# The first attention's normalised rows are all made at its beginning, and GpSimd's weight splits are moved to other places

## The chip, the cores and the metric

The kernel runs on the 8 cores of one Trainium2 chip. The batch is divided: each core has 16 of 128 sequences (1024 rows of 128 numbers) and all weights, and the cores exchange nothing. The metric is the device time in microseconds of the slowest core. A core has five engines with queues of their own, which wait for each other by semaphores alone: PE (TensorE, matmuls and transposes into PSUM), DVE (VectorE), ACT (ScalarE), POOL (GpSimd) and SP (SyncE, which issues DMAs here).

## What is computed

Four blocks in a row, each on the layer norm of x and added to x times a tanh gate:

```python
x = x + jnp.tanh(g_xattn[0]) * _L0_xattn_ref(_layernorm(x, axis=-1), ctx_1024, ctx_1024, ...)
x = x + jnp.tanh(g_ffn[0]) * _L0_ffn_ref(_layernorm(x, axis=-1), ...)
x = x + jnp.tanh(g_xattn[1]) * _L1_xattn_ref(_layernorm(x, axis=-1), ctx_1024, mask_BxS2_bf1, ...)
x = x + jnp.tanh(g_ffn[1]) * _L1_ffn_ref(_layernorm(x, axis=-1), ...)
```

The first attention, which is changed most, has 16 heads of 8 numbers:

```python
qh, kh, vh = heads(q @ Wq.T + bq), heads(k @ Wk.T + bk), heads(v @ Wv.T + bv)
scores = jnp.einsum('bhqd,bhkd->bhqk', qh, kh) / jnp.sqrt(jnp.asarray(Dh, qh.dtype))
attn = jax.nn.softmax(scores, axis=-1)
out = jnp.einsum('bhqk,bhkd->bhqd', attn, vh)
```

The first experts: a sigmoid score for each of 32 experts in 8 groups; the 4 best groups and in them the 8 best experts are weighed by their scores over their sum; each expert is `(silu(x @ wg.T) * (x @ wu.T)) @ wd.T` with 64 hidden numbers, and a shared one is added.

## The kernel before

Each of the four blocks is a function with a block of its own (`attention_0`, `experts_0`, `attention_1`, `experts_1`): every engine has a written out list of instructions in it, and at its end all engines wait for each other. The order on an engine is the order of the code; no scheduler changes it.

**High and low parts.** Large products are made of three: a number is split into a part rounded to the matmul's type (`_hi`) and the rest (`_lo`), and hi x hi, hi x lo and lo x hi are added. Weights come by DMA into a staging buffer and are split there: `weights_high(k)` (ACT) rounds, `weights_low(k)` (POOL) subtracts. The first experts' weights (`w_moe0`) are five chunks of 1280 columns, staged in two halves of one buffer in turn, so SP may load chunk k only when the low part of chunk k-2 is there (`w_split`). The second attention's weights (`w_attn`) are four chunks of 1024, for which POOL does both parts (`attention_parts(k)`), and it splits the transposed context as well (`context_parts`). All of this is done in the first attention, though only chunk 0 to 4 of `w_moe0` are used in the stage after it, and the others two stages later.

**The first attention.** The rows of a core are 8 tiles of 128, in 4 pairs. The loop over pairs i is pipelined: in pass i, PE scores pair i, transposes the probabilities of pair i-1 (`turn`), weighs the values and multiplies the heads out. A pair has two halves t. DVE takes maxima of the scores out of PSUM (`softmax_top`, L524), subtracts them (`softmax_shift`, L528), sums the exponentials (`denominators`, L534 and L536), adds the result to x (`update`) and normalises the rows of the pair after next (`normalize_pair`, L114); ACT makes the exponentials and copies out of PSUM, and masks queries and keys; POOL multiplies the probabilities by the reciprocal sums (`normalize`, L465), which PE's transposes wait for. In the last pass DVE also makes the layer norm for the first experts: variance (L67 to L75), its reciprocal root by a guess (L92) and three steps, z (L114). After it PE turns z, and makes the router's logits; DVE compares the group scores (`score_groups`, L182 and L183) and finds the weights.

```python
for i in range(N):            # POOL, in attention_0
    normalize(i)
    weights_low(i)
    if i < N - 1:
        attention_parts(i + 1)
weights_low(N)
```

**The first experts.** 34 steps g (2 groups of 512 rows, 17 pairs of experts each). In step g PE makes gate and up, spreads the weights, and multiplies out (`down_product`) the hidden numbers of step g - 4. In between, ACT applies silu, DVE multiplies twice, ACT makes `hidden_hi` and POOL `hidden_lo` (L917), in rings of five buffers. `down_product(g)` waits for `hidden_lo` of its step. POOL has nothing else to do there:

```python
for g in range(STEPS - 2):    # POOL, in experts_0
    pool.wait_ge(hidden_hi_ready, g + 1)
    pool.tensor_tensor(hidden_lo[:, g % RING, :], hidden[:, g % RING, :], hidden_hi[:, g % RING, :].bitcast(F32),
                       ALU.subtract).then_inc(hidden_lo_ready, 1)
```

## Time and profile before

| | |
|---|---|
| median of 3 runs | 367.94 us (367.6 to 368.61) |
| the profiled execution | 368.11 us |
| its span on the slowest core, core 2 | 366.3 us |
| spans of the eight cores | 363.8 to 366.3 us |
| first attention, 0 to 84.6 us | PE busy 51.81, DVE 64.25, ACT 49.01, POOL 51.94 us |
| first experts, 84.6 to 177.6 us | PE 89.68, DVE 65.65, ACT 47.25, POOL 41.71 us |
| second attention, 177.6 to 268.7 us | PE 81.86, DVE 70.33, ACT 51.59, POOL 46.26 us |
| second experts, 268.7 to 366.3 us | PE 91.80, DVE 77.37, ACT 69.58, POOL 0 us |

The times of a timeline are counted from the first instruction of the span. An instruction's time includes the time in which it holds the engine without getting on; what it waited for before its start stands as idle time ahead of it, with who released it. The granted clock of PE is 1.00 at 2.4 GHz and 0.50 at 1.2 GHz, and a stretch shows the mean.

### The profile page before, as it was taken

How to read it: one execution, taken by the hardware profiler on the slowest of the kernel's cores; microseconds unless marked ns; L12 is line 12 of the kernel's file. 1: busy time of each engine (PE TensorE's matmuls, PEld its weight loads, DVE VectorE, ACT ScalarE, POOL GpSimd, SP SyncE). 2: the span in 40 equal slices, each digit the busy share in tenths (PEclk: the TensorE clock that was granted, in tenths of full speed). 3: DMA queues.
4: the chain of work that ended last, by engine and by line, in shares of the span. 5: the costliest groups of instructions: out<-in, count | busy, mean ns of one | idle time of the engine just before them, and what ended most of it. 6: DMA issues, size and time to landing. Idle time of an engine off the chain costs nothing. (4 is left out here: it accounts for less than half of the span.)

```text
span 366.3 us, 7111 instructions; the slowest of 8 cores (363.8 to 366.3 us)
## 1 busy us (share of the span) xinstructions
PE 315.2 (86%) x2682; PEld 253.6 (69%) x2682; DVE 277.6 (76%) x563; ACT 217.4 (59%) x372; POOL 139.9 (38%) x105
## 2 busy tenths in 40 slices
PE   1658986467999999999999989989699999999994
PEld 1446765445787778767777877968578787887882
DVE  2498879896858965874398966989749898877876
ACT  2677783641575455355548273755668778777770
POOL 3379875360454564454145695718000000000000
PEclk9989999586999999999999999999899999999999
DMA  4820422000000000000320212300026000810000
GB/s 129 291 77 11 130 73 73 0 0 4 0 0 0 3 1 0 2 0 1 87 89 2 61 57 67 112 2 2 4 21 210 2 0 3 194 37 30 2 1 29
DMA packets 7570, 16.51 MB, mean 45 GB/s; under 512 B 2016, under 2 KB 2656, under 8 KB 7536
## 3 DMA queue, kind: packets, MB, share of 16 engines
q1 hardware_dynamic: 5952, 11.80, 11.1%
q0 software_dynamic: 1152, 4.19, 3.9%
q8 instruction: 21, 0.34, 0.4%
q10 hardware_dynamic: 432, 0.07, 0.1%
q14 instruction: 13, 0.11, 0.1%
HBM read 15.50 MB, written 0.56 MB: 44 GB/s over the span
## 5 line engine op out<-in xcount | busy, mean ns | idle before, releaser
L917 POOL TENSOR_TENSOR e_hidden_lo<-e_hidden,e_hidden_hi 128x512 fp32r<-128x512 f32 x32 | 41.7, 1303 | 53.1 <-ACT e_hidden_hi L930 52.9
L1624 DVE TENSOR_TENSOR e_hidden_lo<-e_active,e_hidden_hi 128x512 fp32r<-128x512 f32 x64 | 43.6, 690 | 13.1 <-ACT e_hidden_hi L1584 11.4
L1593 ACT ACTIVATE e_active<-work,b_sb 128x512 f32<-128x512 f32 x48 | 32.8, 687 | 13.8 <-PE work L1739 13.0
L995 DVE TENSOR_TENSOR e_raised<-e_up,e_gated 128x512 f32<-128x512 f32 (+1 forms) x34 | 23.4, 689 | 22.5 <-PE e_up L845 17.0
L940 ACT ACTIVATE e_gated<-e_gate 128x512 f32<-128x512 f32 (+1 forms) x34 | 20.2, 594 | 25.7 <-PE e_gate L845 25.7
L930 ACT ACTIVATE e_hidden_hi<-e_hidden 128x512 fp32r<-128x512 f32 x34 | 21.3, 628 | 19.4 <-DVE e_hidden L977 19.2
L1584 ACT ACTIVATE e_hidden_hi<-e_active 128x512 fp32r<-128x512 f32 x48 | 29.8, 621 | 0.0
L1283 ACT ACTIVATE a_probs<-a_probs 128x1024 f32<-128x1024 f32 x8 | 8.5, 1061 | 22.5 <-DVE a_probs L1169 22.5
L977 DVE TENSOR_TENSOR e_hidden<-e_spread,e_raised 128x512 f32<-128x512 f32 x32 | 21.8, 680 | 0.0
L719 PE MATMUL a_scores<-a_kz,a_qm 128*128 128x256 f32 x64 | 18.9, 447 | 3.2 <-ACT a_qm L614 3.2
L465 POOL TENSOR_TENSOR a_probs<-a_probs,a_rden 128x1024 f32<-128x1024 f32 x8 | 15.1, 1903 | 14.7 <-DVE a_rden L536 14.6
L1737 PE MATMUL work<-zT_hi,w_hi 128*128 128x512 f32 x48 | 19.5, 406 | 0.1
L843 PE MATMUL e_gate<-zT_hi,w_hi 128*128 128x512 f32 (+1 forms) x34 | 14.6, 431 | 5.4 <-PEq L378 5.4
L1738 PE MATMUL work<-zT_lo,w_hi 128*128 128x512 f32 x48 | 19.0, 396 | 0.0
L1739 PE MATMUL work<-zT_hi,w_lo 128*128 128x512 f32 x48 | 19.0, 396 | 0.0
L1136 POOL TENSOR_TENSOR w_lo<-a_staging,w_hi 128x1024 fp32r<-128x1024 f32 x6 | 14.3, 2391 | 10.5 <-issue 10.5
L719 PEld LDWEIGHTS a_scores<-a_kz,a_qm 128*128 128x128 f32 x64 | 14.0, 231 | 6.1 <-ACT a_qm L614 3.9
L1117 POOL TENSOR_TENSOR a_probs<-a_probs,a_rden 128x512 f32<-128x512 f32 x14 | 14.2, 1044 | 3.2 <-DVE a_rden L1176 3.2
L470 POOL TENSOR_TENSOR w_lo<-a_staging,w_hi 128x1280 fp32r<-128x1280 f32 x5 | 14.7, 2940 | 0.0
L870 PE MATMUL e_spread<-weightsT,pick 128*128 128x512 f32 x32 | 13.3, 414 | 1.4 <-DVE e_hidden L977 1.4
L860 PE MATMUL late<-e_hidden_hi,w_hi 128*128 128x512 f32 (+1 forms) x34 | 13.9, 409 | 0.3 <-DVE e_hidden_lo L1036 0.2
L844 PE MATMUL e_gate<-zT_lo,w_hi 128*128 128x512 f32 (+1 forms) x34 | 13.8, 407 | 0.0
(268 smaller groups left out, 993.1 us busy)
## 6 DMA issues: line engine op xcount, KB each, us to landing
a_staging<-in_w_moe POOLq DMA_DIRECT2D x8, 512.0 KB, 4.3
e_spread<-f_rows SPq DMA_DIRECT2D x16, 256.0 KB, 7.3
a_staging<-in_w_moe SPq DMA_DIRECT2D x5, 640.0 KB, 7.2
fa_q<-in_w_attn SPq DMA_DIRECT2D x4, 512.0 KB, 8.1
out<-x_sb SPq DMA_DIRECT2D x2, 256.0 KB, 2.1
x_sb<-in_x SPq DMA_DIRECT2D x1, 384.0 KB, 7.6
ctxT_sb<-in_ctxT SPq DMA_DIRECT2D x1, 384.0 KB, 7.6
a_v_in<-in_v_in SPq DMA_DIRECT2D x1, 320.0 KB, 8.3
```

The lines of the kernel that those rows point to most:

```text
L719: last = pe.matmul(scores[:, t, half, :, b, :], q, kz[:, 2 * t + b, :, :], start=True, stop=True)
L917: pool.tensor_tensor(hidden_lo[:, g % RING, :], hidden[:, g % RING, :], hidden_hi[:, g % RING, :].bitcast(F32), ALU.subtract).then_inc(hid ...
L930: act.activation(hidden_hi[:, g % RING, :], hidden[:, g % RING, :], ACT.Copy, bias=0.0).then_inc(hidden_hi_ready, 1)
L940: act.activation(gated[0:m, g % 2, :], gate[0:m, g % 2, :], ACT.Silu, bias=0.0).then_inc(gated_ready, 1)
L977: dve.tensor_tensor(hidden[:, g % RING, :], spread[:, j % 2, :], raised[:, g % 2, :], ALU.mult).then_inc(hidden_ready, 1)
L995: dve.tensor_tensor(raised[0:m, g % 2, :], up[0:m, g % 2, :], gated[0:m, g % 2, :], ALU.mult).then_inc(raised_ready, 1)
L1584: act.activation(hidden_hi[:, g % RING, :], active[:, g % 4, :], ACT.Copy, bias=0.0).then_inc(hi_ready, 1)
L1593: act.activation(active[:, q % 4, :], up_bank(q), ACT.Gelu, bias=s.b1[:, q:q + 1]).then_inc(active_ready, 1)
L1624: dve.tensor_tensor(lo, active[:, g % 4, :], hi.bitcast(F32), ALU.subtract).then_inc(lo_ready, 1)
L1737: pe.matmul(up_bank(q), w_hi, z_hi, start=True, stop=False)
L1738: pe.matmul(up_bank(q), w_hi, z_lo, start=False, stop=False)
L1739: pe.matmul(up_bank(q), w_lo, z_hi, start=False, stop=True).then_inc(s.up_mm, 1)
```

## The change

All z of the first attention are made ahead of the loop: `z` gets 8 tiles instead of 2, and `normalize_pair` of pairs 1 to 3 stands behind the statistics of all tiles. POOL's work is put elsewhere: `context_parts` from the beginning to the end of pass 1; in the last pass the split of chunk 3 stands ahead of the product by the reciprocal sums and waits for the third variance; chunk 4's split goes into the first experts, in halves behind steps 4 and 6, and so do chunks 2 and 3 of `w_attn`, in halves behind steps 14 to 17. For that, the even half of the staging buffer (`kept_staging`) lives on through the experts. ACT makes the high part of chunk 3 one pass earlier, behind that of chunk 2; at its end it waits for the loads of `w_attn`, so that POOL need not. PE waits for the two halves of chunk 4 at steps 7 and 12 of `down_product`.

```diff
         bv, bq_masked = sb("bv", [P, D]), sb("bq_masked", [P, 4])
-        z, zT = sb("z", [P, 2, D]), sb("zT", [P, 2 * P])
+        z, zT = sb("z", [P, NT, D]), sb("zT", [P, 2 * P])
         qm, kz = sb("qm", [P, 4, 4, S]), sb("kz", [P, 4, 4, S])
...
         heads = sb("heads", [P, 2, 2, 2, S])
-        staging = sb("staging", [P, 2, CHUNK0])
+        staging = [s.kept_staging, sb("staging", [P, CHUNK0])]
         mask_rows = sb("mask_rows", [NT, P], U8)
...
             for k in range(2):
-                sp.dma_start(staging[:, k, :], a["w_moe0"][:, k * CHUNK0:(k + 1) * CHUNK0]).then_inc(w_loaded[k], 16)
+                sp.dma_start(staging[k][:, :], a["w_moe0"][:, k * CHUNK0:(k + 1) * CHUNK0]).then_inc(w_loaded[k], 16)
             for k in range(2, 4):
...
                 sp.wait_ge(w_split, k - 1)
-                sp.dma_start(staging[:, k % 2, :], a["w_moe0"][:, k * CHUNK0:(k + 1) * CHUNK0]).then_inc(w_loaded[k % 2], 16)
+                sp.dma_start(staging[k % 2][:, :], a["w_moe0"][:, k * CHUNK0:(k + 1) * CHUNK0]).then_inc(w_loaded[k % 2], 16)
 
...
             pool.memset(s.weightsT[:, :, :].bitcast(F32), 0.0)
             pool.memset(s.mask_add[:, :].bitcast(F32), 0.0)
             pool.drain()
-            context_parts()
             constants()
             attention_parts(0)
             for i in range(N):
+                if i == N - 1:
+                    pool.wait_ge(s.ln.variance_ready, 3)
+                    weights_low(i)
                 normalize(i)
-                weights_low(i)
                 if i < N - 1:
-                    attention_parts(i + 1)
-            weights_low(N)
+                    weights_low(i)
+                if i == 0:
+                    attention_parts(1)
+                if i == 1:
+                    context_parts()
 
         @block.vector
         def _(dve):
...
             def normalize_pair(k):
-                if k > 0:
-                    dve.wait_ge(zT_mm, k)
-                s.ln.normalized(dve, z, 2 * k, 2).then_inc(z_ready, 1)
+                s.ln.normalized(dve, z[:, 2 * k:2 * k + 2, :], 2 * k, 2).then_inc(z_ready, 1)
 
...
             s.ln.over_root(dve, 2, NT - 2, 1)
-            normalize_pair(1)
+            for k in range(1, N):
+                normalize_pair(k)
             dve.wait_ge(zeroed, 1)
...
                     f0.normalize(dve, 0)
-                if i + 2 < N:
-                    normalize_pair(i + 2)
                 denominators(i, 0)
...
                     keep_turned(i - 1, 1)
                 if i < N - 1:
                     weights_high(i)
-            weights_high(N - 1)
+                if i == N - 2:
+                    weights_high(N - 1)
             weights_high(N)
             f0.high_part(act, 0, front)
             f0.score(act, 0, front)
...
             act.wait_ge(gates, 1)
+            for k in range(2):
+                act.wait_ge(attn_loaded[k], 32)
 
...
                 for t in range(2):
-                    last = pe.transpose(early[:, t * P:(t + 1) * P], z[:, t, :], s.ident[:, :])
+                    last = pe.transpose(early[:, t * P:(t + 1) * P], z[:, 2 * k + t, :], s.ident[:, :])
                 last.then_inc(zT_mm, 1)
...
                     pe.wait_ge(hidden_lo_ready, g + 1)
                 else:
                     pe.wait_ge(last_lo_ready, g - STEPS + 3)
+                if g in (7, 12):
+                    pe.wait_ge(chunk_ready, 1 if g == 7 else 2)
                 if g == 0:
                     pe.wait_ge(attended_added, 1)
                 elif j == 0:
...
 
         @block.gpsimd
         def _(pool):
+            def weights_low(half):
+                c = slice(half * CHUNK0 // 2, (half + 1) * CHUNK0 // 2)
+                to = slice(4 * CHUNK0 + c.start, 4 * CHUNK0 + c.stop)
+                pool.tensor_tensor(s.w_lo[:, to], s.kept_staging[:, c], s.w_hi[:, to].bitcast(F32),
+                                   ALU.subtract).then_inc(chunk_ready, 1)
+
+            def attention_parts(k, half):
+                c = slice(half * 512, (half + 1) * 512)
+                to = slice(k * 1024 + c.start, k * 1024 + c.stop)
+                pool.tensor_copy(s.attn_hi[:, to], attn_staging[:, k % 2, c])
+                pool.drain()
+                pool.tensor_tensor(s.attn_lo[:, to], attn_staging[:, k % 2, c], s.attn_hi[:, to].bitcast(F32), ALU.subtract)
+
             for g in range(STEPS - 2):
                 pool.wait_ge(hidden_hi_ready, g + 1)
                 pool.tensor_tensor(hidden_lo[:, g % RING, :], hidden[:, g % RING, :], hidden_hi[:, g % RING, :].bitcast(F32),
                                    ALU.subtract).then_inc(hidden_lo_ready, 1)
+                if g in (4, 6):
+                    weights_low(g // 2 - 2)
+                if 14 <= g < 18:
+                    attention_parts(2 + (g - 14) // 2, g % 2)
 
         @block.scalar
         def _(act):
...
         s.late = ctx.enter_context(nc.psum_tensor("late", [P, 512], F32))
-        with nc.sbuf_tensor("pick0", [P, E0, I0], F32R) as s.pick0:
+        with nc.sbuf_tensor("pick0", [P, E0, I0], F32R) as s.pick0, nc.sbuf_tensor("kept_staging", [P, CHUNK0], F32) as s.kept_staging:
             attention_0(nc, s, a)
```

POOL in the last two passes of the first attention, in the kernel before (`w_lo` the low parts of the experts' weights, `attn` the second attention's, `a_probs` the probabilities):

```order
L470 TENSOR_TENSOR w_lo<-a_staging,w_hi 128x1280
L482 CAST attn_hi<-fa_q 128x1024
L484 TENSOR_TENSOR attn_lo<-fa_q,attn_hi 128x1024
L465 TENSOR_TENSOR a_probs<-a_probs,a_rden 128x1024 x2
L470 TENSOR_TENSOR w_lo<-a_staging,w_hi 128x1280
L482 CAST attn_hi<-fa_q 128x1024
L484 TENSOR_TENSOR attn_lo<-fa_q,attn_hi 128x1024
L465 TENSOR_TENSOR a_probs<-a_probs,a_rden 128x1024 x2
L470 TENSOR_TENSOR w_lo<-a_staging,w_hi 128x1280 x2
L378 UNCONDITIONAL_BRANCH
```

The same place in the changed kernel (`cT` the transposed context):

```order
L470 TENSOR_TENSOR w_lo<-a_staging,w_hi 128x1280
L475 CAST cT_hi<-ctxT_sb 128x1024
L477 TENSOR_TENSOR cT_lo<-ctxT_sb,cT_hi 128x1024
L465 TENSOR_TENSOR a_probs<-a_probs,a_rden 128x1024 x2
L470 TENSOR_TENSOR w_lo<-kept_staging,w_hi 128x1280
L470 TENSOR_TENSOR w_lo<-a_staging,w_hi 128x1280
L465 TENSOR_TENSOR a_probs<-a_probs,a_rden 128x1024 x2
L378 UNCONDITIONAL_BRANCH
```

The last two products are now the last instructions of the block; the split of chunk 3 has moved ahead of them, chunk 4's and two pieces of `attn` are gone, and the context has taken the place of one of these.

POOL at the first experts, in the kernel before, with the ends of the blocks around them:

```order
L378 UNCONDITIONAL_BRANCH
L913 UNCONDITIONAL_BRANCH
L917 TENSOR_TENSOR e_hidden_lo<-e_hidden,e_hidden_hi 128x512 x32
L805 UNCONDITIONAL_BRANCH
L1110 UNCONDITIONAL_BRANCH
```

And in the changed kernel, to the second of four halves:

```order
L938 TENSOR_TENSOR e_hidden_lo<-e_hidden,e_hidden_hi 128x512 x5
L926 TENSOR_TENSOR w_lo<-kept_staging,w_hi 128x640
L938 TENSOR_TENSOR e_hidden_lo<-e_hidden,e_hidden_hi 128x512 x2
L926 TENSOR_TENSOR w_lo<-kept_staging,w_hi 128x640
L938 TENSOR_TENSOR e_hidden_lo<-e_hidden,e_hidden_hi 128x512 x8
L932 CAST attn_hi<-fa_q 128x512
L934 TENSOR_TENSOR attn_lo<-fa_q,attn_hi 128x512
L938 TENSOR_TENSOR e_hidden_lo<-e_hidden,e_hidden_hi 128x512
L932 CAST attn_hi<-fa_q 128x512
L934 TENSOR_TENSOR attn_lo<-fa_q,attn_hi 128x512
```

The 32 low parts of hidden stand as before, with six pieces of weights between them.

DVE at the beginning of the loop, in the kernel before (`a_z` the normalised rows, `a_top` the maxima, `a_den` the sums):

```order
L86 RECIPROCAL ln_rstd<-ln_step 128x6
L114 TENSOR_SCALAR a_z<-x_sb,ln_mean,ln_rstd 128x128 x2
L524 TENSOR_REDUCE a_top<-a_scores 128x16
L528 TENSOR_TENSOR a_below_top<-a_scores,a_top 128x1024
L524 TENSOR_REDUCE a_top<-a_scores 128x16
L528 TENSOR_TENSOR a_below_top<-a_scores,a_top 128x1024
L114 TENSOR_SCALAR a_z<-x_sb,ln_mean,ln_rstd 128x128 x2
L534 TENSOR_REDUCE a_den<-a_probs 128x16
L536 RECIPROCAL a_rden<-a_den 128x16
```

And in the changed kernel:

```order
L86 RECIPROCAL ln_rstd<-ln_step 128x6
L114 TENSOR_SCALAR a_z<-x_sb,ln_mean,ln_rstd 128x128 x6
L528 TENSOR_REDUCE a_top<-a_scores 128x16
L532 TENSOR_TENSOR a_below_top<-a_scores,a_top 128x1024
L528 TENSOR_REDUCE a_top<-a_scores 128x16
L532 TENSOR_TENSOR a_below_top<-a_scores,a_top 128x1024
L538 TENSOR_REDUCE a_den<-a_probs 128x16
L540 RECIPROCAL a_rden<-a_den 128x16
```

The two tiles of z between the second subtraction and the first sum have moved ahead of the first maximum.

## Rows read from the trace of the kernel before

**Rows 1.** List of the cores: span and mean granted clock of TensorE.

```profile
core 2: 366.3 us, clock 0.967
```

**Rows 2.** Stretch by engine, first experts: busy time (instructions), clock, DMA share, GB/s.

```profile
84.60:177.60 93.00, 89.68 (x390) 68.66 (x391) 65.65 (x155) 47.25 (x83) 41.71 (x32) 0.97 0.00 1
```

**Rows 3.** Timeline, VectorE: start, duration, line, output and inputs, shapes.

```profile
13.66 0.60 DVE L114 TENSOR_SCALAR a_z<-x_sb,ln_mean,ln_rstd 128x128 f32<-128x128 f32 x2
...
22.08 2.62 DVE L114 TENSOR_SCALAR a_z<-x_sb,ln_mean,ln_rstd 128x128 f32<-128x128 f32 x2
```

**Rows 4.** Timeline, VectorE, last pair and end of the first attention.

```profile
56.29 0.56 DVE L67 TENSOR_TENSOR ln_mean<-ln_stats 128x4 f32<-128x4 f32 x1
56.77 1.06 DVE L68 TENSOR_TENSOR ln_rstd<-ln_stats 128x4 f32<-128x4 f32 x1
...
57.98 2.36 DVE L71 TENSOR_SCALAR ln_mean<-ln_mean 128x4 f32<-128x4 f32 x1
...
63.26 0.16 DVE L92 TENSOR_SCALAR ln_rstd<-ln_var 128x4 int32<-128x4 int32 x1
...
73.51 3.09 DVE L182 TENSOR_TENSOR larger<-f_groups 128x256 f32<-128x256 f32 x1
...
79.71 0.43 DVE L189 TENSOR_TENSOR equal<-equal,tri_sb 128x256 f32<-128x256 f32 x1
...
84.32 0.29 DVE L256 TENSOR_TENSOR f_masked<-f_masked,f_total 128x128 f32<-128x128 f32 x1 [0.42 <-issue]
```

**Rows 5.** Timeline, GpSimd, first attention.

```profile
22.18 2.44 POOL L484 TENSOR_TENSOR attn_lo<-fa_q,attn_hi 128x1024 fp32r<-128x1024 f32 x1 [0.15 <-issue]
...
53.92 2.91 POOL L470 TENSOR_TENSOR w_lo<-a_staging,w_hi 128x1280 fp32r<-128x1280 f32 x1
56.77 1.04 POOL L482 CAST attn_hi<-fa_q 128x1024 fp32r<-128x1024 f32 x1
57.96 2.36 POOL L484 TENSOR_TENSOR attn_lo<-fa_q,attn_hi 128x1024 fp32r<-128x1024 f32 x1
...
73.42 5.94 POOL L470 TENSOR_TENSOR w_lo<-a_staging,w_hi 128x1280 fp32r<-128x1280 f32 x2
```

**Rows 6.** Line L182 later in the program: ns (min/median/max), first and last start.

```profile
L182 DVE TENSOR_TENSOR larger<-f_logit x2: 425/426/426, 257.1 to 292.4; 128x256 f32<-128x256 f32 x2
```

**Rows 7.** Timeline, PE; idle time before and who ended it in brackets.

```profile
40.17 1.09 PE L729 MATMUL a_turned<-ident_sb,a_probs 128*128 128x128 f32 x8 [0.39 <-POOL a_probs L465]
...
60.59 0.97 PE L753 MATMUL late<-a_v_in,a_heads 128*64 128x64 f32 x16 [0.50 <-ACT a_heads L634]
67.06 1.12 PE L145 MATMUL a_scores<-ident_sb,z 128*128 128x128 f32 x4 [5.51 <-DVE z L114]
...
78.56 0.97 PE L753 MATMUL late<-a_v_in,a_heads 128*64 128x64 f32 x16 [0.50 <-ACT a_heads L634]
84.98 0.76 PE L843 MATMUL e_gate<-zT_hi,w_hi 128*128 128x512 f32 x1 [5.45 <-PEq L378]
```

**Rows 8.** Timeline, ScalarE, first attention.

```profile
24.44 1.07 ACT L628 ACTIVATE a_probs<-a_below_top 128x1024 f32<-128x1024 f32 x1
...
51.24 1.30 ACT L639 ACTIVATE w_hi<-a_staging 128x1280 fp32r<-128x1280 f32 x1
```

**Rows 9.** Stretches of 2 us, columns PE, PEld, DVE, ACT, POOL, clock, DMA, GB/s.

```profile
64.00:66.00 2.00, 0.00 (x0) 0.00 (x0) 1.40 (x9) 2.00 (x3) 0.00 (x0) 0.93 0.00 0
...
86.00:88.00 2.00, 2.00 (x7) 1.41 (x6) 1.39 (x11) 0.60 (x1) 0.00 (x0) 0.50 0.01 4
```

**Rows 10.** Timeline, VectorE, second step of the first experts.

```profile
90.92 0.69 DVE L995 TENSOR_TENSOR e_raised<-e_up,e_gated 128x512 f32<-128x512 f32 x1 [1.92 <-PE e_up L845]
```

**Rows 11.** Timeline, GpSimd, low parts of steps 14 and 18.

```profile
128.02 1.29 POOL L917 TENSOR_TENSOR e_hidden_lo<-e_hidden,e_hidden_hi 128x512 fp32r<-128x512 f32 x1 [0.41 <-ACT e_hidden_hi L930]
...
136.61 1.29 POOL L917 TENSOR_TENSOR e_hidden_lo<-e_hidden,e_hidden_hi 128x512 fp32r<-128x512 f32 x1 [1.01 <-ACT e_hidden_hi L930]
```

**Rows 12.** Timeline, PE, the product that uses the low part of step 18.

```profile
141.16 0.40 PE L860 MATMUL late<-e_hidden_hi,w_hi 128*128 128x512 f32 x1
```

More of the change, by code:

```diff
@@ L469, in weights_low @@
                 pool.wait_ge(w_hi_ready, k + 1)
-                pool.tensor_tensor(s.w_lo[:, c], staging[:, k % 2, :], s.w_hi[:, c].bitcast(F32), ALU.subtract).then_inc(w_split, 1)
+                pool.tensor_tensor(s.w_lo[:, c], staging[k % 2][:, :], s.w_hi[:, c].bitcast(F32), ALU.subtract).then_inc(w_split, 1)
             def context_parts():
@@ L638, in weights_high @@
                 act.wait_ge(w_loaded[k % 2], 16 * (k // 2 + 1))
-                act.activation(s.w_hi[:, k * CHUNK0:(k + 1) * CHUNK0], staging[:, k % 2, :], ACT.Copy, bias=0.0).then_inc(w_hi_ready, 1)
+                act.activation(s.w_hi[:, k * CHUNK0:(k + 1) * CHUNK0], staging[k % 2][:, :], ACT.Copy, bias=0.0).then_inc(w_hi_ready, 1)
             for dst, src in first_on_scalar:
@@ L826, in experts_0 @@
         yT_ready, y_mm, x_new, attended_added = sem("yT_ready"), sem("y_mm"), sem("x_new"), sem("attended_added")
+        chunk_ready = sem("chunk_ready")
+        attn_staging = fa.q[:, :, :].rearrange("p (u c) t -> p u (c t)", u=2)
         block = ctx.enter_context(nc.Block())
```

## The prediction

> **What bounds the kernel now.** I read the list of cores first: the slowest core spans 366.3 us [rows 1], and the profiled execution took 368.11 us, so 1.8 us lie outside the span. It stands 0.17 us above the median of the runs, 367.94 us. The chain of waits does not reach back to the stage that is changed, so I went on by stages. In the first experts PE is busy 89.68 of 93.00 us [rows 2]: that stage is bound by PE, and whatever makes PE start it earlier comes out at the end, since the stages after it hang on it by block ends alone. So two questions remain: how much earlier do the experts start, and how much longer do they take.
>
> Then the timeline of VectorE in the first attention, beside GpSimd's. Two tiles of z take 0.60 us there at the beginning, and 2.62 us in the loop [rows 3], with GpSimd's subtraction from 22.18 to 24.62 us beside them: they end when it ends. The same in the last pair, where three tiny instructions of the variance (four numbers a row) take 0.56, 1.06 and 2.36 us [rows 4], against GpSimd's instructions that end at 56.83, 57.81 and 60.32 us [rows 5]. The last and largest is the comparison of group scores: 79.71 - 73.51 = 6.20 us for two instructions and a drain [rows 4], beside two splits of w_lo of 5.94 us in all [rows 5]. The same two shapes take 0.43 us each without GpSimd [rows 6]. VectorE ends the block at 84.32 + 0.29 = 84.61 us, PE has nothing after 79.53 and starts the experts at 84.98 [rows 4, 7]. The end of the attention is VectorE's alone, and it stands behind GpSimd. The maximum and the subtraction, which read PSUM, fit in 63.26 - 60.34 = 2.9 us with the end of the variance [rows 4].
>
> **z of all pairs at the beginning.** Six tiles instead of two at 13.66 us cost 4 x 0.30 = 1.2 us, while VectorE would wait anyway for the first scores; GpSimd is idle there. Out of the loop go two pairs of 2.62 us. Little of it is on the path: the next sum waits for the exponential that ScalarE starts at 24.44 us, behind its masked queries [rows 8], and the pair after it repeats the pattern. What does come through is PE's wait of 0.39 us for GpSimd's product in front of the transposes at 40.17 us [rows 7]: the first sum of that pair is ready 2 us earlier. Against it stands the second split of w_hi that ScalarE now does at the end of pair 2: 1.30 us [rows 8] ahead of a copy of heads that an output product waits for. It delays PE's last scores by some 0.7 us (1.30 less the 0.39 and small waits, an estimate), and these have to be there only when the variance is done, so about 0.1 is left. Net gain 0.3 us; bounds -1.0 (the split wholly on the path) and 2.
>
> **The variance in the last pair.** It lost 0.40 + 0.90 + 2.20 = 3.5 us (the three rows, less 0.16 us each, which the guess takes on four numbers at 63.26 us [rows 4]). Now GpSimd has only the split of chunk 2 there, 2.91 us long as at 53.92 us [rows 5]; by the shift of 0.3 to 0.4 us it ends near 56.45, and the first instruction waits about 0.45 us for it. Then GpSimd waits itself, by the new wait on the third variance. Queued behind that wait are the split of chunk 3 and the last two products, for which nobody asks before the last exponential. The split runs beside maximum and subtraction and is 2.9 long; these take about 2.5 us (from the end of the third row at 60.34 to the guess at 63.26 are 2.9, some 0.4 of them still the variance), so the guess of the root meets the split's last 0.4 us. Gain 3.5 - 0.45 - 0.4 = 2.6 us; bounds 1.5 and 3.4.
>
> **The turn of z and the clock.** PE was idle from the outputs of pair 2, at 60.59 + 0.97 = 61.56 us, to 67.06 us [rows 7], and its granted clock fell from 1.00 to 0.50 only towards the end of that: from 64 to 66 us, with PE idle throughout, the mean is still 0.93 [rows 9]. The turn then took 1.12 us [rows 7]. With z ready 2.9 us earlier (67.06 - 2.9 = 64.2) and PE's outputs 0.3 later, PE is idle for 2.3 us, and over as much after 61.56 the trace shows the clock at 1.00; so the four transposes should take half: 0.5 us gained, bounds 0 and 0.6.
>
> **The comparison.** Nothing of GpSimd stands beside it now but the last product, which ends about when it starts, as before. Two times 0.43 us, pipelined, and a drain: 0.85 us for 6.20. Gain 5.35 us, bounds 3.4 (the product of 1.9 us overlaps it) and 5.4.
>
> Sum at the end of the attention: 0.3 + 2.6 + 0.5 + 5.35 = 8.75 us. VectorE ends near 75.9; PE's tail, which ended at 79.53, moves by the same 3.4 us and by the faster clock to about 75, so VectorE still ends last, by little.
>
> **The start of the experts.** PE was idle 5.45 us and starts at a clock of 0.50 [rows 7, 9]; VectorE's second product then waits 1.92 us for PE [rows 10]. With PE idle for only 1 to 2 us the clock should stay at 1.00 (2.4 GHz), and VectorE's own work fills that time. Gain 1.9 us, bounds 0 and 2.5.
>
> **The splits in the experts.** Moved here are chunk 4 of w_lo in two halves and chunks 2 and 3 of the attention's weights in four. A half of chunk 4 (about 1.5 us, half of 2.91) after steps 4 and 6 delays a low part of hidden by under 1 us, and PE takes it up a whole step later: nothing. The four other halves stand after four steps in a row. A whole piece is 1.19 us from the cast's start to the subtraction's, and 2.36 for that [rows 5]; a half is between 1.78 (proportional) and 1.97 (the subtraction as long as the 512 wide one of 1.29 us at 128.02 [rows 11]). I take 1.9, nearer that row of the same width. A step then takes GpSimd 1.3 + 1.9 = 3.2 us against 2.15 before ((136.61 - 128.02) / 4). The low part of step 18 starts at 128.02 + 4 x 3.2 = 140.8 and ends at 142.1; PE asked for it at 141.16 [rows 12]. With 0.1 for the semaphore PE loses 1.1 us, and as PE is the bound it does not get it back. Bounds 0.5 and 7.6 (four halves with no cover at all). The Trainium skill's page "Perfetto Trace Analysis" (GPSIMD Engine Instruction) says that a GpSimd instruction's span in a profile is unreliable and that the spacing of starts should be taken. Here it matters a little: by spans the cast is 1.04 and a half 1.7, and the loss would be 0.3 us; I keep to starts.
>
> VectorE's copy at step 16 can meet one of the halves and then waits for its end; hidden of that step is wanted a step later, so this is covered. The page "SBUF — State Buffer" (Who interferes with whom) says that whichever of the two engines starts first holds the shared ports for its whole instruction; rows 3 to 5 agree where GpSimd is first. Where VectorE is first, GpSimd would wait: its copy's few tenths would come on top of the 1.1 us.
>
> The other moved parts cost nothing: the context's split runs in pair 1 beside a maximum and a subtraction and is wanted only in the second attention; the DMA of chunk 4 is issued when chunk 2 is split, at the same point as before, and ScalarE comes to it after the last exponential. No queue on SP has more to do.
>
> **Sum.** 368.11 - 8.75 - 1.9 + 1.1 = 358.6 us, and 358.4 against the median of the runs.
>
> **The rivals.**
> A. The clock falls all the same in the short idle stretches: 0.5 and 1.9 us are not gained, 360.8 us. For it: the clock had fallen by the end of the 5.5 us, and my 2.3 us hangs on the gains before it; against it: the 0.93 of 64 to 66 us, after an idle stretch longer than these.
> B. GpSimd falls behind in the experts: the ring of five buffers closes, PE stands in all four steps. 7.6 instead of 1.1 us: 364.9 us. For it: GpSimd works almost without a gap there; against it: two low parts of slack when it begins.
> C. The blocking only moves: the last product overlaps the comparison by its whole 1.9 us, 360.3 us. For it: both hang on the same sum of VectorE, 2 us apart.
> D. The other side: all that is moved into the experts is paid there in full. 2.91 + 2 x 3.55 = 10.0 us, with 0.9 for the extra halves 10.9, and PE, standing every step, loses the clock as well (A): 368.11 - 8.25 + 10.9 = 370.8, 370.6 against the median. It decides from the point where more than 8.25 us of the six halves are uncovered. Against it: a low part waits about a step for PE today (136.61 + 1.3 against 141.16).
> E. The early loop gives more than 0.3 us, up to 2: 356.7 us.
>
> **How the numbers follow.** The forecast 0.52 (357.2 to 359.8), A 0.15, B 0.12, C 0.08, E 0.08, D 0.05. About 0.3% is what a measurement of this kernel can tell from no change. A, C and E are faster; B is faster in most of its extent, and 0.03 of it reaches back to no change; D is slower. Faster 0.92, same 0.03, slower 0.05. The range 356.0 to 362.8 leaves out D, the upper half of B and a little below.
>
> **What would show it.** After: no two z tiles over 0.7 us on VectorE in the loop; the comparison at 0.43 us an instruction; PE's start of the experts near 76.2 us with the clock at 1.00; one gap of about 1 us on PE near step 18, waiting for GpSimd's low part. A block start later than 78 us, a clock of 0.50 behind it, or gaps at steps 15 to 18 of over 3 us in all would make the prediction wrong.

## The result and the profile after

The changed kernel takes 361.25 us in the median of four runs (360.88 to 361.65), the kernel before beside it 368.09; the ratio is 0.9819, 95% interval 0.9803 to 0.9835. That is faster by six times the 0.3% that the prediction took as the least that a measurement can tell. The forecast was 358.4 us, its range 356.0 to 362.8: sign and range hold, and the likeliest value is 2.85 us too low. One of its terms was mis-sized, and two of its steps failed.

The list of the cores after; of before, [rows 1] show the slowest of eight that spanned 363.8 to 366.3 us:

```profile
core 0: 355.3 us, clock 0.977
core 1: 357.6 us, clock 0.967
core 2: 355.6 us, clock 0.981
core 3: 356.3 us, clock 0.972
core 4: 355.7 us, clock 0.981
core 5: 359.9 us, clock 0.969
core 6: 358.1 us, clock 0.974
core 7: 355.9 us, clock 0.976
```

Core 2, on which the prediction was worked out, got 10.7 us shorter, and it is now among the fastest. The cores have spread from 2.5 to 4.6 us, and the slowest is another; in the other three runs it is core 6, core 4 and again core 5. So two questions follow: is each step right on core 2, and what does core 5 lose?

VectorE's timeline on core 2 (start, duration, line), which answers to [rows 3, 4]: the six early tiles, the statistics, the variance, the guess of the root, the comparison, the last instruction of the block.

```profile
13.93 1.63 DVE L114 TENSOR_SCALAR a_z<-x_sb,ln_mean,ln_rstd 128x128 f32<-128x128 f32 x6
...
55.29 0.49 DVE L61 BATCH_NORM_STATS2 ln_stats<-x_sb 128x6 f32<-128x128 f32 x2
55.85 0.56 DVE L67 TENSOR_TENSOR ln_mean<-ln_stats 128x4 f32<-128x4 f32 x1
...
56.64 0.17 DVE L71 TENSOR_SCALAR ln_mean<-ln_mean 128x4 f32<-128x4 f32 x1
...
59.73 0.48 DVE L92 TENSOR_SCALAR ln_rstd<-ln_var 128x4 int32<-128x4 int32 x1
...
69.83 0.43 DVE L182 TENSOR_TENSOR larger<-f_groups 128x256 f32<-128x256 f32 x1
...
70.67 0.43 DVE L189 TENSOR_TENSOR equal<-equal,tri_sb 128x256 f32<-128x256 f32 x1
...
75.28 0.29 DVE L256 TENSOR_TENSOR f_masked<-f_masked,f_total 128x128 f32<-128x128 f32 x1 [0.42 <-issue]
```

L71 takes 0.17 us where it took 2.36, the comparison 70.67 - 69.83 = 0.84 us where it took 6.20. GpSimd's timeline on the same core shows where the splits went, and the wait that was added:

```profile
53.48 2.91 POOL L470 TENSOR_TENSOR w_lo<-kept_staging,w_hi 128x1280 fp32r<-128x1280 f32 x1
57.28 2.90 POOL L470 TENSOR_TENSOR w_lo<-a_staging,w_hi 128x1280 fp32r<-128x1280 f32 x1 [0.88 <-DVE ln_var L75]
```

The first ends at 56.39, where L67 ends (55.85 + 0.56); the second begins after the variance and ends at 60.18, and the guess at 59.73 ends with it. Not every instruction of VectorE is held up beside GpSimd: the statistics (L61), which read x from SBUF wholly inside the first split, take 0.49 us, as they do at 77.33 us with GpSimd idle. PE's timeline there, which answers to [rows 7]:

```profile
60.69 0.97 PE L757 MATMUL late<-a_v_in,a_heads 128*64 128x64 f32 x16 [0.50 <-ACT a_heads L635]
63.85 0.66 PE L145 MATMUL a_scores<-ident_sb,z 128*128 128x128 f32 x4 [2.19 <-DVE z L114]
66.50 1.88 PE L162 MATMUL a_scores<-f_router,zT 128*128 128x32 f32 x8 [1.99 <-DVE zT_lo L155]
...
74.85 0.97 PE L757 MATMUL late<-a_v_in,a_heads 128*64 128x64 f32 x16 [0.50 <-ACT a_heads L635]
76.14 0.47 PE L849 MATMUL e_gate<-zT_hi,w_hi 128*128 128x512 f32 x1 [0.32 <-PEq L378]
```

The experts start at 76.14 instead of 84.98. The turn of z runs at full clock, but then the clock falls: the stretches of the logits (66 to 74 us) and of the experts' start on core 2 (busy times by engine, then the granted clock):

```profile
66.00:74.00 8.00, 7.40 (x68) 6.03 (x72) 7.20 (x29) 5.15 (x9) 3.13 (x2) 0.61 0.00 0
76.00:84.00 8.00, 7.87 (x35) 6.19 (x36) 6.56 (x25) 4.11 (x7) 1.30 (x1) 1.00 0.01 2
```

PE's tail, mostly at 1.2 GHz, ends at 74.85 + 0.97 = 75.82, VectorE at 75.57: PE now ends the block, by a little.

Core 5 is already late when the last pass begins. The first scores of that pass on core 2 and on core 5:

```profile
49.62 1.89 PE L723 MATMUL a_scores<-a_kz,a_qm 128*128 128x256 f32 x8
```

```profile
50.76 3.55 PE L723 MATMUL a_scores<-a_kz,a_qm 128*128 128x256 f32 x8
```

They start 1.14 us later on core 5. Of that, 0.38 us are there at the first scores of all (13.97 against 13.59), and most of the rest comes from the transposes of the second pass, core 2 first, then core 5, where the granted clock is 0.50 at that time:

```profile
28.59 1.04 PE L733 MATMUL a_turned<-ident_sb,a_probs 128*128 128x128 f32 x8
```

```profile
29.06 1.67 PE L733 MATMUL a_turned<-ident_sb,a_probs 128*128 128x128 f32 x8
```

In the last pass each of the two first scores follows a wait of 1 us for masked queries and four small products. On core 5 the clock is 0.50 right behind them, on core 2 it is 1.00. Cores 1, 3 and 5 show this (clock 0.79 from 48 to 56 us, the others 1.00), and they start the experts at 78.1, 77.3 and 78.3 us, the others at 76.1 to 77.0. On core 5 the experts start 2.1 us behind core 2: 1.1 from before the last pass, 1.0 from there on. In the kernel before, two cores had the same fall there (0.61 and 0.69 from 50 to 54 us), and it cost them nothing. Its core 1 is 0.63 us behind core 2 at the first scores of the last pass (50.69 against 50.06) and 0.40 at the start of the experts; in the changed kernel 1.02 become 2.00. All eight started the experts between 84.5 and 85.5: the loss lay behind VectorE's wait, which is gone.

Where the forecast's span (366.3 - 8.75 - 0.8 = 356.75 us) and core 5's 359.9 part, by the starts of three lines and the end of the trace:

| | before, core 2 | forecast | after, core 2 | after, core 5 |
|---|---|---|---|---|
| experts start | 85.0 | 76.2 | 76.1 | 78.3 |
| first experts | 92.6 | 91.8 | 92.3 | 92.3 |
| from there to the second experts' first output | 95.2 | 95.2 | 93.7 | 96.0 |
| from there to the end | 93.5 | 93.5 | 93.4 | 93.3 |

So 2.0 us of the gap on core 5 are in the first attention, 0.5 in the first experts and 0.8 in the second attention; 0.2 come back at the end. The 0.8 is made of three parts, and only the first is the clock. At the end of the second attention PE waits 3.3 us ahead of the last output's 24 products, and the clock has fallen to 0.50 for some of them or for all. They take 4.4 us on core 2 before, 4.5 on core 2 after and 5.5 on core 5. The group of eight of these products on core 2 and on core 5 (busy us, mean ns, idle before):

```profile
L1425 PE MATMUL late<-a_o_hi,attn_hi 128*128 128x256 f32 x8 | 3.0, 381 | 3.3 <-DVE a_o_lo L1206 3.3
```

```profile
L1425 PE MATMUL late<-a_o_hi,attn_hi 128*128 128x256 f32 x8 | 3.5, 432 | 3.3 <-DVE a_o_lo L1206 3.3
```

The second part is GpSimd. PE's transposes wait for its products by the reciprocal sums. Counted from the start of the stage (168.46 us on core 2, 170.55 on core 5), these begin at 55.7 us on core 2 and at 57.0 us on core 5:

```profile
224.15 4.05 POOL L1142 TENSOR_TENSOR a_probs<-a_probs,a_rden 128x512 f32<-128x512 f32 x4
```

```profile
227.56 4.04 POOL L1142 TENSOR_TENSOR a_probs<-a_probs,a_rden 128x512 f32<-128x512 f32 x4
```

That puts core 5 1.3 us behind core 2. The third part is a wait that core 2 had before, alone among the eight, and that no core has after. PE waited 1.21 us for two tiles of VectorE's fa_z, which took 2.85 us beside GpSimd's products and the cast behind them; that put it 1.4 us behind core 2 of after:

```profile
217.05 0.41 PE L345 MATMUL late<-ident_sb,fa_z 128*128 128x128 f32 x2 [1.21 <-DVE fa_z L114]
```

The forecast's 95.2 us have this wait in them.

### The profile page after: what moved, and what is told of

It is laid out like the page before. It is cut to its first block and busy times, and to the rows that moved or that the text cites. A ratio compares the mean times of both kernels' runs of the same rounds, so it can differ in the third digit from the quotient of the medians.

```text
span 359.9 us, 7122 instructions; the slowest of 8 cores (355.3 to 359.9 us)
## 1 busy us (share of the span) xinstructions
PE 317.3 (88%) x2682; PEld 254.2 (71%) x2682; DVE 264.3 (73%) x563; ACT 217.7 (60%) x372; POOL 140.2 (39%) x110
## 5 line engine op out<-in xcount | busy, mean ns | idle before, releaser
L723 PE MATMUL a_scores<-a_kz,a_qm 128*128 128x256 f32 x64 | 21.0, 487 | 3.2 <-ACT a_qm L615 3.2
L723 PEld LDWEIGHTS a_scores<-a_kz,a_qm 128*128 128x128 f32 x64 | 15.0, 245 | 6.6 <-ACT a_qm L615 3.9
L878 PE MATMUL e_spread<-weightsT,pick 128*128 128x512 f32 x32 | 13.3, 417 | 1.4 <-DVE e_hidden L1002 1.4
L538 DVE TENSOR_REDUCE a_den<-a_probs 128x16 f32<-128x1024 f32 x8 | 9.7, 1213 | 6.0 <-ACT a_probs L629 6.0
L851 PE MATMUL e_gate<-zT_hi,w_lo 128*128 128x512 f32 (+1 forms) x34 | 13.5, 396 | 0.0
```

The lines of the kernel that those rows point to most:

```text
L723: last = pe.matmul(scores[:, t, half, :, b, :], q, kz[:, 2 * t + b, :, :], start=True, stop=True)
```

## The experiments

My theory: VectorE lost its time to GpSimd's subtractions, as predicted; what the forecast missed is the four halves in a row (0.5 us) and PE's clock on the slowest core. Rival 1: GpSimd's work among the experts costs all that was missed. Rival 2: the stretches that changed are bound by PE and ScalarE anyway. All ratios are to the kernel before on the same chip in the same session. "Against after" is the difference to 0.9819, times 368 us. The mean over the cores' spans, which moves less from run to run than the slowest, stands beside it; that of before was 364.0 to 364.3 in these sessions. The intervals of e4 and e6 reach to after, so their 0.7 us are not clear of no change.

| run | ratio, 95% interval | against after, us | mean core, us |
|---|---|---|---|
| after | 0.9819, 0.9803 to 0.9835 | | 356.9 |
| e1, z alone | 1.0042, 1.0026 to 1.0059 | +8.2 | 365.1 |
| e2, chunk 4 back | 0.9897, 0.9875 to 0.9919 | +2.9 | 360.0 |
| e3, no wait | 0.9871, 0.9850 to 0.9891 | +1.9 | 359.3 |
| e4, halves at 14, 17, 20, 23 | 0.9800, 0.9777 to 0.9822 | -0.7 | 356.5 |
| e5, halves at 14, 16, 18, 20 | 0.9756, 0.9735 to 0.9776 | -2.3 | 354.2 |
| e6, PE busy in the first attention | 0.9801, 0.9781 to 0.9821 | -0.7 | 356.6 |
| e7, PE busy at the end of the second | 0.9770, 0.9753 to 0.9786 | -1.8 | 355.0 |
| e8, e5 to e7 together | 0.9718, 0.9696 to 0.9739 | -3.7 | 353.4 |
| e9, e5 and e7 | 0.9679, 0.9658 to 0.9700 | -5.2 | 353.2 |
| e10, e8 and PE busy longer | 0.9630, 0.9613 to 0.9648 | -7.0 | 351.2 |

**z alone (e1).** The kernel before with this part only:

```diff
-        z, zT = sb("z", [P, 2, D]), sb("zT", [P, 2 * P])
+        z, zT = sb("z", [P, NT, D]), sb("zT", [P, 2 * P])
...
-            normalize_pair(1)
+            for k in range(1, N):
+                normalize_pair(k)
...
-                if i + 2 < N:
-                    normalize_pair(i + 2)
```

> Undo all but one part: the kernel before with nothing but z of all pairs made at the beginning (eight tiles of z kept, no wait for TensorE before a pair). My theory: this part alone brings next to nothing, since the loop waits elsewhere and the end of the block is set by VectorE's wait behind GpSimd; 0.3 us faster than before at most, 367.5 to 368.1 us. Rival (the early z is the gain, the placing of GpSimd's work the lesser part): 3 us or more faster, 365 us or less.

Neither held: it is slower, by 1.5 us (1.0 to 2.2 by the interval). VectorE's loop lost its stretched tiles, the comparison stayed as long as before (core 4):

```profile
73.78 3.09 DVE L182 TENSOR_TENSOR larger<-f_groups 128x256 f32<-128x256 f32 x1
76.79 3.11 DVE L183 TENSOR_TENSOR equal<-f_groups 128x256 f32<-128x256 f32 x1
```

What is new stands at the beginning. Here GpSimd still splits the context there, and the six early tiles of z meet that and, on core 7, the cast behind it:

```profile
13.24 5.76 DVE L114 TENSOR_SCALAR a_z<-x_sb,ln_mean,ln_rstd 128x128 f32<-128x128 f32 x6
```

```profile
14.24 2.34 POOL L477 TENSOR_TENSOR cT_lo<-ctxT_sb,cT_hi 128x1024 fp32r<-128x1024 f32 x1 [0.24 <-issue]
```

They take 5.76 us, where after has 1.63, and VectorE comes to its first maximum late. On four cores it starts that at 18.4 to 21.0 us, and these start the experts at 86.4 to 88.8. The other four start it at 17.0 to 17.4 and the experts at 85.3, within the 84.5 to 85.5 of before. PE's clock falls in the last pass on seven cores (0.57 to 0.94 from 50 to 54 us), against two before, but this does not sort them: the four that are on time all have it, and core 7, without it, is late. So the early z is no gain by itself, and it needs the context's split out of its way, which the change moves as well.

**Chunk 4 split whole in the attention again (e2).**

```diff
                 if i == 1:
                     context_parts()
+            weights_low(N)
...
-                if g in (4, 6):
-                    weights_low(g // 2 - 2)
```

> The kernel after, with one placing undone: the last chunk of w_lo is split whole at the end of the first attention again instead of in two halves among the first experts. My theory (what VectorE loses is the time in which GpSimd's subtraction holds it up): GpSimd subtracts from about 71.5 to 74.4 us, the comparison waits at it for some 2.6 us instead of 0.8 in all, and of that 2.0 to 2.6 us reaches the start of the experts: 363.3 to 363.9 us, and up to 1.9 us more if TensorE's clock falls there as before. Rival (TensorE's chain at half clock ends the block, so that VectorE's wait is covered): no more than 0.7 us slower, 361.3 to 362 us.

The theory's case, with part of the clock's 1.9 us. GpSimd's split, then VectorE's comparison (core 2):

```profile
70.57 2.90 POOL L470 TENSOR_TENSOR w_lo<-kept_staging,w_hi 128x1280 fp32r<-128x1280 f32 x1
```

```profile
70.66 3.09 DVE L182 TENSOR_TENSOR larger<-f_groups 128x256 f32<-128x256 f32 x1
73.67 0.41 DVE L183 TENSOR_TENSOR equal<-f_groups 128x256 f32<-128x256 f32 x1
74.16 0.43 DVE L189 TENSOR_TENSOR equal<-equal,tri_sb 128x256 f32<-128x256 f32 x1
```

74.16 - 70.66 = 3.50 us instead of 0.84. L182 ends 0.3 us behind the split (73.75 against 73.47), L183 takes its own time. The experts start 2.4 us later in the mean over the cores, and take 93.5 instead of 92.3, since PE waits 2.4 us ahead of them and the clock falls there (0.50 from 82 to 84 us on core 2). One split beside the comparison is nearly half of what two cost in [rows 4].

**No wait for the variance (e3).**

```diff
                 if i == N - 1:
-                    pool.wait_ge(s.ln.variance_ready, 3)
                     weights_low(i)
```

> The kernel after without GpSimd's wait for the third variance, so that the fourth chunk is subtracted beside the variance instead of behind it. My theory: VectorE's short variance steps wait for the subtraction, some 2.4 us as in the kernel before, less the 0.2 us by which the next step waits now; the turn of z and all behind it come 2.0 to 2.4 us later: 363.2 to 363.7 us. Rival (the stretch is bound by TensorE and ScalarE): within 0.5 us of after, 361.3 to 361.8 us.

+1.9 us, a little under the theory. The split begins at 57.77 and ends at 60.69, and VectorE's first row of four numbers ends with it (core 2):

```profile
58.24 2.47 DVE L67 TENSOR_TENSOR ln_mean<-ln_stats 128x4 f32<-128x4 f32 x1
60.63 0.15 DVE L68 TENSOR_TENSOR ln_rstd<-ln_stats 128x4 f32<-128x4 f32 x1
```

From L67 to z it is 8.4 us where after has 6.8, so the wait is worth 1.6 us there. e2 and e3 settle the main question: VectorE's variance and its comparison, where they meet a GpSimd subtraction, end with it or up to 0.3 us behind it, and the delay comes out at the end of the kernel. The Trainium skill's page "SBUF — State Buffer" (Who interferes with whom), where the first of the two engines holds the shared ports to the end of its instruction, agrees with these rows; GpSimd is first in both. But VectorE's instructions that read SBUF are not all held. On core 2 of after two sums of exponentials (L538, at 34.05 and 46.34 us) stand wholly beside such subtractions and take 1.21 us each, as with GpSimd idle (63.71 us), and the statistics above take their 0.49.

**Halves apart (e4, e5).** e4 first:

```diff
-                if 14 <= g < 18:
-                    attention_parts(2 + (g - 14) // 2, g % 2)
+                if g in (14, 17, 20, 23):
+                    attention_parts(2 + (g - 14) // 6, (g - 14) // 3 % 2)
```

> The kernel after with the four halves of the second attention's weights split behind the experts' steps 14, 17, 20 and 23 instead of behind 14, 15, 16 and 17. My theory: the halves cost 1.6 us where they stand in a row (GpSimd needs 3.25 us a step there against about 2.9 of the others), and nearly nothing apart: 1.3 to 1.6 us faster than after, 359.6 to 360.0 us; the rest of what the forecast missed is TensorE's clock on the slowest core. Rival 1 (GpSimd's work among the experts costs all that the forecast missed): 2.5 us or more faster, 358.7 us or less. Rival 2 (the start of new code on GpSimd costs it, not the row of halves): within 0.5 us of after.

Less than expected by the theory and by rival 1. PE's products step by step say why. In after (core 2), the down products of steps 16 to 19, as [rows 12]:

```profile
125.45 0.49 PE L868 MATMUL late<-e_hidden_hi,w_hi 64*128 64x512 f32 x1
128.69 0.50 PE L868 MATMUL late<-e_hidden_hi,w_hi 128*128 128x512 f32 x1 [0.44 <-POOL e_hidden_lo L938]
131.92 0.51 PE L868 MATMUL late<-e_hidden_hi,w_hi 128*128 128x512 f32 x1 [0.66 <-POOL e_hidden_lo L938]
134.78 0.40 PE L868 MATMUL late<-e_hidden_hi,w_hi 128*128 128x512 f32 x1
```

The same steps before are 2.62, 2.31 and 2.76 us apart (136.23, 138.85, 141.16, 143.92), here 3.24, 3.23 and 2.86: 1.6 us lost. In e4 steps 16 to 22 are as far apart as before, so three halves cost nothing; but the fourth stands at step 23, beside VectorE's variance. There two rows of four numbers end with GpSimd's cast and subtraction (L92 0.47, L100 1.11 us instead of 0.16 each), and PE waits for VectorE and then runs at half clock (0.60 to 0.63 us a product instead of 0.40; core 4):

```profile
139.65 0.61 POOL L932 CAST attn_hi<-fa_q 128x512 fp32r<-128x512 f32 x1
140.40 1.29 POOL L934 TENSOR_TENSOR attn_lo<-fa_q,attn_hi 128x512 fp32r<-128x512 f32 x1
```

```profile
140.61 1.11 DVE L100 SCALAR_TENSOR_TENSOR ln_step<-ln_rstd 128x4 f32<-128x4 f32 x1
```

```profile
143.71 0.51 PE L878 MATMUL e_spread<-weightsT,pick 128*128 128x512 f32 x1 [1.91 <-DVE e_hidden L1002]
```

So I moved the four clear of that, `if g in (14, 16, 18, 20)`, with nothing else changed:

> The kernel after with the four halves of the second attention's weights behind the experts' steps 14, 16, 18 and 20. With 14, 17, 20 and 23 the first three cost nothing by TensorE's products step by step, and the loss came back at the fourth, where VectorE updates x. My theory: the halves cost 1.6 us where they stand in a row, and no more than 0.3 with one step between them: 1.3 to 1.6 us faster than after, 359.6 to 360.0 us, and the first experts take 90.5 to 91.0 us on each core instead of 92.3. Rival (a half costs its 0.4 us wherever it stands): 92.3 us again and within 0.5 us of after.

The first experts take 90.7 us on all cores, 1.6 less, as expected. The whole gain is larger, 2.3 us and 2.6 in the mean core. The rest lies in the second attention, which four cores pass 1.3 to 1.5 us faster than core 2 of after and four 0.5 to 0.7 slower, where core 5 of after had lost 2.3. On the four fast cores the clock does not fall at its end, which e7 takes up, and the 24 products take 3.0 us. Whether the edit brings that or chance is not shown.

**PE kept busy (e6 to e10).** In e6 PE multiplies the identity by itself into a free bank of scores; nothing reads the products:

```diff
+            def fill(i, n, half=0):
+                pe.wait_ge(shifted, 2 * i + 1)
+                for _ in range(n):
+                    pe.matmul(scores[:, 0, half, :, :, :].rearrange("p g b j -> p (g b j)")[:, 0:P],
+                              s.ident[:, :], s.ident[:, :], start=True, stop=True)
...
                     turn(i - 1, 1)
+                    fill(i, 2)
                     output(i - 1, 0)
                 if i + 1 < N:
+                    fill(i, 3)
                     pe.wait_ge(qk_ready, i + 2)
...
+            fill(N - 1, 6)
             f0.turn_z(pe, 0, front)
+            fill(N - 1, 6, 1)
             pe.wait_ge(rest_loaded, 16 * len(rest))
             f0.logits(pe, 0, front)
```

> The kernel after, and TensorE multiplies the identity by itself into a bank of scores that is free where it waits in the first attention: 2 products before an output and 3 before the values in passes 0 to 2, 6 before the turn of z and 6 before the logits; nothing reads them. My theory (the rest of what the forecast missed is TensorE's clock, which falls behind these waits on some cores in the loop and on all at the logits): the clock stays at 1.00 up to the experts, the logits take 0.95 us instead of 1.89, the experts start within 0.5 us of each other on all cores, at 75.0 to 75.8 us instead of 76.1 to 78.3, and the slowest core ends 1.5 to 2.5 us earlier: 358.8 to 359.8 us. Rival (the cores differ for another reason, and what is added stands in the way): the experts start 2 us apart as before and the time is that of after or up to 1.5 us more.

Half of each. The clock stays at 1.00 through the logits, and the logits take 1.05 us instead of 1.88, but the experts start only at 75.3 to 77.3 us, and the slowest core gains 0.7. On three cores the first experts take 1.4 us longer. Core 1 shows why: PE, now quicker through its tail, waits 1.75 us at the block's end, and the fall comes at the start of the experts (the same columns as above):

```profile
74.00:76.00 2.00, 0.55 (x13) 0.41 (x11) 1.40 (x10) 0.00 (x0) 0.00 (x0) 0.99 0.00 0
76.00:78.00 2.00, 1.70 (x4) 1.44 (x5) 1.49 (x5) 0.04 (x1) 0.00 (x0) 0.50 0.02 4
```

The second attention takes 0.9 us more than in after in the mean over the cores (95.1 against 94.3), all of it ahead of its last output; on cores 3, 5, 6 and 7, which lose most, PE waits there for GpSimd's products as on core 5 of after.

In e7 ten such products stand ahead of the last output of the second attention, instead:

```diff
+                if k == N - 1:
+                    for _ in range(10):
+                        pe.matmul(turned[:, 0:P], s.ident[:, :], s.ident[:, :], start=True, stop=True)
                 pe.wait_ge(o_ready, 4 * k + 4)
```

> The kernel after with 10 such products where TensorE waits 3.3 us at the end of the second attention, ahead of its last output. My theory: the 24 products of that output run at full clock on all cores, 2.4 to 2.8 us in all instead of 3.9 to 5.3, so that the cores that lose most there (5 and 6 in the profile of after) gain 2 to 2.6 us and the others 1 to 1.5: 359 to 360 us. Rival (the second experts do not wait for this output alone, or the added products end too late): within 0.5 us of after.

As expected. The 24 products take 3.1 us on every core instead of 4.5 to 5.5, with no fall of the clock. The group that took 381 and 432 ns in the mean is now (core 5):

```profile
L1428 PE MATMUL late<-a_o_hi,attn_hi 128*128 128x256 f32 x8 | 2.3, 292 | 0.6 <-DVE a_o_lo L1206 0.6
```

> All three together: halves behind steps 14, 16, 18 and 20, and TensorE busy where it waits in the first attention and at the end of the second. My theory: the gains add, since they lie one behind the other on TensorE's path: 1.4 + 1.5 to 2.0 + 1.5 to 2.2, so 355.5 to 357 us, with the cores within 2 us of each other. Rival (clock falls that are kept away in one place come back in another, or the slowest core is only another one): less than 3 us faster than after, 358.3 us or more.

Together 3.7 us, between the two: more than the rival, less than the sum. The cores lie 3.8 us apart in the profile, not 2. To see which part is missing:

> The kernel after with the halves behind steps 14, 16, 18 and 20 and the 10 added products at the end of the second attention, nothing added in the first. By its runs against the kernel before on the same chip, after took 0.982 of it, halves apart 0.976, the second attention kept busy 0.977, all three 0.972. My theory: the two gains add, 0.971 to 0.973 of before, and what was added in the first attention brings no more than 1 us to all three, since the clock that it keeps up there falls at the start of the experts instead on some cores (3 of 8 in its profile). Rival 1 (the added products of the first attention are a loss on the whole): 0.970 or less. Rival 2 (they carry the gain): 0.975 or more.

By the ratio this is rival 1's case, and the gains of e5 and e7 add up and more (-5.2; the parts -2.3 and -1.8). But e8 and e9 come from two sessions, their intervals meet, and their mean cores differ by 0.2 us: that the short fill of e6 is a loss is not shown, only that it brings nothing clear. In the profiles the experts start 1.1 us earlier in e8 than in e9 in the mean, and the second attention takes 0.5 us more, the first experts 0.2. So e10 fills the waits that were left:

```diff
+            for _ in range(5):
+                pe.matmul(scores[:, 0, 0, :, :, :].rearrange("p g b j -> p (g b j)")[:, 0:P],
+                          s.ident[:, :], s.ident[:, :], start=True, stop=True)
             pe.wait_ge(qk_ready, 1)
...
-                    fill(i, 3)
+                    fill(i, 3 if i > 0 else 13)
...
             turn(N - 1, 0)
+            fill(N - 1, 3, 1)
             weigh_values(N - 1, 0)
...
             output(N - 1, 1)
+            fill(N - 1, 4, 1)
```

> All three, and TensorE kept busy also where it still waits in the first attention: 5 products of the identity ahead of the first scores (it waits 3.2 us there), 13 instead of 3 ahead of the first values (3.9 us), 3 ahead of the last pair's first weighing of values and 4 behind its last output. My theory: the clock stays at 1.00 on all cores from the first scores into the experts; the first scores take 1.9 instead of 3.8 us, those of the second pass 1.9 instead of 3.0 to 3.8, and no core loses 1.4 us at the start of the experts: 2.5 to 4.5 us faster than with all three, 0.960 to 0.965 of the kernel before. Rival (the clock falls again a stage later, or VectorE ends the first attention whatever TensorE's clock): within 1 us of all three, 0.969 to 0.975.

354.68 us against 368.36 beside it, within the theory's ratios, and faster than both kernels; against e9, from the same session, it is 1.8 us faster. The clock is 1.00 on all eight cores from 18 to 30 us, and in the three stretches that were looked at above. Core 2:

```profile
48.00:56.00 8.00, 7.40 (x69) 5.74 (x69) 6.08 (x12) 7.12 (x11) 6.20 (x3) 1.00 0.01 2
66.00:74.00 8.00, 7.01 (x97) 6.11 (x98) 7.12 (x29) 4.97 (x10) 2.69 (x2) 1.00 0.01 2
76.00:84.00 8.00, 8.00 (x37) 6.18 (x37) 6.62 (x25) 4.74 (x8) 1.72 (x2) 1.00 0.00 0
```

One thing did not come: the first scores take 1.99 us on four cores and still 3.56 to 3.78 on the other four, and the experts start at 72.9 to 75.5 us.

## Why the prediction was right, and where it was not

- **z at the beginning, 0.3 us.** On core 2 the variance begins 0.44 us earlier (55.85 against 56.29). That GpSimd is idle beside the early tiles holds only with the context's split moved: without that, the part makes the kernel 1.5 us slower (e1).
- **The variance, 2.6 us.** With the step before, z is turned 67.06 - 63.85 = 3.2 us earlier; 2.9 were forecast. Both small waits that the working named are there: less the usual 0.16 us, 0.40 at L67 and 0.32 at the guess, for 0.45 and 0.4. Without the wait on the variance, 1.6 us are lost on the spot and 1.9 in the time (e3).
- **The turn of z, 0.5 us.** 0.66 instead of 1.12, after PE had waited 2.19 us.
- **The comparison, 5.35 us.** 5.36 (e2 for the cause).
- **What ends the block.** This step failed: the clock was taken as kept once the turn ran at 1.00. It fell behind the next wait, of 1.99 us, so PE's tail was no faster (9.3 us from the logits on, 9.4 before) and ended last, not VectorE. On core 2 that costs 0.25 us, and the start of the experts came out at 76.14 where 76.23 was forecast.
- **The start of the experts, 1.9 us.** The first down product comes 8.61 us behind the start instead of 10.50: 1.89.
- **The splits in the experts, 1.1 us lost.** The place (steps 17 and 18, PE waiting for GpSimd) was right, the size was 1.6. The four steps of GpSimd take 13.3 us, not 12.8. A half takes 2.0 us, not 1.9, and the first of the new subtractions starts 1.09 us behind the start of its cast instead of 0.76, with nothing waited for; so it is on all eight cores. (The working's upper figure of 1.97 for a half comes to 1.89 from the rows that it names, 1.19 / 2 + 1.29.) The Trainium skill's page "Perfetto Trace Analysis" (GPSIMD Engine Instruction) advises starts rather than spans. By spans the loss would have been 0.3 us, so the measurement is on the side of starts and beyond. The halves of w_lo cost nothing, as forecast.
- **The sum.** This step failed: it took the span of the slowest core before, subtracted the terms of that core, and let it stand for the slowest of eight after. Core 2 does as told, but that is luck in part. It is the first of the eight to start the experts; in the mean they start 8.0 us earlier (85.0 to 77.0), not 8.75. It ends at 355.6 us, below the forecast's 356.75, because its wait for fa_z in the second attention is gone, and that no term of the forecast touched. On cores 1, 3 and 5 the fall in the last pass was covered by the wait that the change removed. The prediction named such covers for the edits it costed at nothing, and not for what the other cores were hiding. Rival A has the clock in it, in another place than where it fell.
- **The signs that it gave.** Core 2 shows them: the experts start at 76.14 with the clock at 1.00, and PE waits for GpSimd's low part at steps 17 and 18, 1.1 us in all. But a start later than 78 us was to make the prediction wrong, and cores 1 and 5 start at 78.1 and 78.3.

Of the 2.85 us, 0.5 is the halves. Most of the rest is PE's clock on the slowest core. On core 5 the first attention lies 2.0 us above the forecast; 0.4 of that is there at its first scores, the rest builds up where the clock is 0.50. At the end of the second attention the clock costs it 1.0 us against core 2 before; there the wait for GpSimd (1.3) and the wait for fa_z that is gone (1.4) nearly cancel. Products in PE's waits alone take away 1.8 us at the end of the second attention (e7, to after) and 1.8 more in the first (e10, to e9), and with that also falls that the forecast's core had before. Why the clock falls on some cores and not on others stays open. Of rival 1, e4 and e5 leave 1.6 us. Rival 2 is refuted by e2 and e3.

## What to carry to other kernels

A split or subtraction of GpSimd belongs beside VectorE's waits, or beside work that it does not hold up in the trace: here what reads PSUM, sums and statistics. Work of VectorE that is moved needs the same look at its new place (e1). Pieces that share a queue with a paced step belong one to every second step, clear of VectorE's short chains. When a wait that covers all cores is removed, look at every core's trace of before for what it hid there, and forecast the slowest of them, not the one that is slowest now: what makes that one slow may be a wait of its own, as for fa_z here. Where PE waits ahead of a stage that it bounds, products that nothing reads can cost less than the clock that is lost; where a wait was left behind them, as in e6, the fall moved there on three cores.

## What was not expected of the hardware

The granted clock of the same program at the same place differs between the cores of one run: 1.00 on five of them and 0.79 on three, from 48 to 56 us, behind the same wait. Ten products of no use (2.5 us of PE) made the kernel 1.8 us faster. Which cores fall, and why half of them still take 3.6 to 3.8 us for the first scores behind five added products, is open.
